# Second layer of a two-layer attention kernel: projecting queries and keys for two pairs of sequences at once

### Which function is being tuned?

```python
def attention(q, k, v, mask):                       # 16 heads of 16 features
    scores = jnp.einsum('bhqd,bhkd->bhqk', q, k) / jnp.sqrt(jnp.float32(HD))
    scores = scores * mask - 10000.0 * (1.0 - mask)
    probs = jax.nn.softmax(scores, axis=-1)
    return jnp.einsum('bhqk,bhkd->bhqd', probs, v)

x = _L0_xattn_ref(x, ctx_2048, ...)
ln_out = layernorm(x, ln1_s, ln1_b)
q, k, v = jnp.split(ln_out @ w_qkv + b_qkv, 3, axis=-1)
ctx = merge_heads(attention(split_heads(q), split_heads(k), split_heads(v), ltor_mask))
x = x + ctx @ w_ao + b_ao
q = layernorm(x, ln2_s, ln2_b) @ w_q + b_q
k, v = jnp.split(encoder_states @ w_kv + b_kv, 2, axis=-1)
ctx = merge_heads(attention(split_heads(q), split_heads(k), split_heads(v), cross_mask))
x = x + ctx @ w_co + b_co
return x + gelu(layernorm(x, ln3_s, ln3_b) @ w1 + b1) @ w2 + b2
```

### What does the change do?

Queries and keys of the self attention, and keys of the cross attention, are projected for two pairs (256 tokens) with one set of matmuls, every second step. The normalized tokens of two pairs and the context tokens of two pairs are transposed together, and have their own buffers, two deep. The queries of the cross attention and all values stay by the pair. The value bias is multiplied by the output weights once and added to the output bias, so `yh` and `yl` are each one operation without a bias. The normalized tokens `xc` are made by GpSimd instead of VectorE. The exponentials of the last two rows of heads move to the start of the next half, one group before `yh` and one behind it; the second projection part and half of the transposes of the probabilities stand between the transposes of `yn` and the output projection on TensorE. All steps are written out, without a loop.

```diff
-        with eng.Fori(5, NP - 1) as i:
-            step(i)
...
+        for i in range(FIRST, LAST + 1):
+            for stage in halves(i):
+                half(i, *stage)
+            after(i)
...
+        def norm(o, p):                                   # GpSimd
...
+            nc.gpsimd.tensor_scalar(o.xc[:, 0 if o.cross else p % 2], x1[:, p], o.mv[:, 0:1], o.rstd[:],
+                                    ALU.subtract, ALU.mult).then_inc(o.done["xc"], 1)
...
-                for g in range(G):
-                    nc.scalar.activation(o.yh[:, g], Y[:, g * TOK:(g + 1) * TOK], ACT.Identity,
-                                         bias=obias[:, 2 * G + g:2 * G + g + 1]).then_inc(o.done["yh"], 1)
+                nc.scalar.copy(o.yh[:].rearrange("p g t -> p (g t)"), Y[:, 0:G * TOK]).then_inc(o.done["yh"], 1)
...
+                nc.vector.tensor_tensor(o.yl[:].rearrange("p g t -> p (g t)"), Y[:, 0:G * TOK],
+                                        o.yh[:].rearrange("p g t -> p (g t)").bitcast(F32), ALU.subtract
+                                        ).then_inc(odone["yl"], 1)
...
-                nc.vector.scalar_tensor_tensor(o.xc[:], x1[:, f1], o.mv[:, 0:1], o.rstd[:].broadcast_to([P, D]),
-                                               ALU.subtract, ALU.mult).then_inc(odone["xc"], 1)
...
+            if i == 0:                                    # TensorE: the value bias through the output weights
+
+                for n, (bias, raw) in enumerate(((bias1, w.ao), (bias2, w.co))):
+                    for g in range(G):
+                        last = mm(Y[:, n * D:(n + 1) * D], bias[:, 2 * G + g:2 * G + g + 1].broadcast_to([P, TOK]),
+                                  raw[:, g], start=(g == 0), stop=(g == G - 1))
+                last.then_inc(s_bo, 1)
+                pe.wait_ge(s_lo, 7)
+                pe.wait_ge(s_bof, 2)
...
+        def self_product(m, d, kt, base):
+
+            cols = slice(m * P, (m + 1) * P)
+            return three(QK[:, base:base + 2 * TOK], wqkv_hi[:, kt, cols], wqkv_lo[:, kt, cols],
+                         SELF.hh[:, d % 2, kt], SELF.hl[:, d % 2, kt], kt)
+
+        def cross_q(m, kt):
+            cols = slice(m * P, (m + 1) * P)
+            return three(QK[:, m * TOK:(m + 1) * TOK], wcq_hi[:, kt, cols], wcq_lo[:, kt, cols],
+                         CROSS.hh[:, 0, kt], CROSS.hl[:, 0, kt], kt)
+
+        def cross_k(d, g, kt):
+            cols = slice(g * P, (g + 1) * P)
+            return three(QK[:, D:2 * D], wkv_hi[:, kt, cols], wkv_lo[:, kt, cols], ctxh[:, d % 2, kt], ctxl[:, d % 2, kt],
+                         kt)
...
+            projections(i, a, f2, True)
+            if pair(b2) is not None:
 
                 pe.wait_ge(o.done["yn"], b2 + 1)
                 for g in range(G):
                     last = nc.tensor.transpose(Y[:, g * TOK:(g + 1) * TOK], o.yn[:, g * P:(g + 1) * P], ident[:])
                 last.then_inc(o.done["yT"], 1)
...
+            projections(i, a, f2, False)
+            if pair(b1) is not None:
+                transpose_p(i, a, b1, 0)
+            if pair(b2) is not None:
+
+                pe.wait_ge(o.done["yl"], b2 + 1)
...
+                for g in range(G):
+                    last = three(VO[:, D:2 * D], o.yh[:, g], o.yl[:, g], hi[:, g], lo[:, g], g)
+                last.then_inc(o.done["o"], 1)
+            if pair(b1) is not None:
+                transpose_p(i, a, b1, 1)
```

More of the change, by code:

```diff
@@ L838, in at, with pair, count, halves @@
[L838 to L850, removed]
+    ND = NP // 2
+    FIRST, LAST = -1, NP + 3
+    def pair(p):
+        return p if 0 <= p < NP else None
+    def count(n, top=NP):
+        return max(0, min(n, top))
+    def halves(i):
+        yield SELF, CROSS, i, i - 1, i - 2, i - 3, i - 4
+        yield CROSS, SELF, i - 2, i - 3, i + 3, i, i - 1
@@ new lines, in norm_pairs, with self_double, ctx_double, q_double @@
+    def norm_pairs(i, o):
+        if o.cross:
+            return [i - 2] if pair(i - 2) is not None else []
+        return [0, 1, 2] if i == FIRST else [i + 3] if pair(i + 3) is not None else []
+    def self_double(i):
+        d = 0 if i == FIRST else (i + 2) // 2 if i % 2 == 0 else None
+        return d if d is not None and 0 <= d < ND else None
+    def ctx_double(i):
+        return (i + 1) // 2 if i % 2 == 1 and (i + 1) // 2 < ND else None
+    def q_double(i):
+        d = 0 if i == 0 else (i + 1) // 2 if i % 2 == 1 else None
+        return d if i >= 0 and d is not None and d < ND else None
@@ L858, in load @@
             wait(sp, CROSS.done["masked"], 2 * p)
             wait(sp, s_ma, p)
[L860 to L861 removed]
+            sp.dma_start(m_cross[:], cross_mask[p * 2:p * 2 + 2, 0].rearrange("n q k -> (n q) k")).then_inc(s_cm, 16)
+        load_ctx(0)
+        load_ctx(1)
+        load_mask(0)
         w_mlp.load(sp)
[L863 to L865 removed]
+        for d in range(1, ND):
+            load_ctx(2 * d)
+            load_ctx(2 * d + 1)
+            if d >= 2:
+                load_mask(2 * d - 3)
+                load_mask(2 * d - 2)
@@ L867, in _ @@
+        for p in range(2 * ND - 3, NP):
+            load_mask(p)
     @block.gpsimd
@@ L893, in after, with half @@
                 pool.wait_ge(s_const, 7)
-        def half(a, f2, b1, f1, sm, b2):
-            done, o = a.done, other(a)
+            if i == 0:
+                pool.wait_ge(s_bof, 2)
+        def norm(o, p):
+            pool.wait_ge(o.done["veps"], p + 1)
+            wait(pool, o.done["xc"], p)
+            nc.gpsimd.tensor_tensor(o.rstd[:], o.veps[:], neghalf[:], ALU.pow).then_inc(o.done["rstd"], 1)
+            pool.wait_ge(o.done["rstd"], p + 1)
+            wait(pool, o.done["transposed"], p if o.cross else p // 2)
+            nc.gpsimd.tensor_scalar(o.xc[:, 0 if o.cross else p % 2], x1[:, p], o.mv[:, 0:1], o.rstd[:],
+                                    ALU.subtract, ALU.mult).then_inc(o.done["xc"], 1)
+        def half(i, a, o, f2, b1, f1, sm, b2):
+            done = a.done
             def add_mask(j):
@@ L903, in add_mask @@
                 nc.gpsimd.tensor_tensor(part, part, bc(term[:], 1, 8), ALU.add).then_inc(o.done["mask_added"], 1)
-            if sm is not None:
+            if pair(sm) is not None:
                 add_mask(0)
[L907 to L911, removed]
+            for p in norm_pairs(i, o):
+                norm(o, p)
+            if pair(sm) is not None:
                 add_mask(1)
@@ L916, in half @@
                                         ).then_inc(o.done["shifted"], 1)
-            if f2 is not None and a.cross:
+            if pair(f2) is not None and a.cross:
                 pool.wait_ge(s_cm, 16 * (f2 + 1))
@@ L952, in after, with exps @@
                 split_high(nc, raw, hi, scale).then_inc(w_mlp.high, 1)
[L954 to L957, removed]
+        def exps(a, p, r):
+            act.wait_ge(a.done["nmax"], 2 * p + 2)
+            for h in range(2 * G):
+                last = nc.scalar.activation(a.t[:, r, h], a.t[:, r, h], ACT.Exp, bias=a.nmax[:, r, h:h + 1])
+            last.then_inc(a.done["exp"], 1)
@@ new lines, in self_high, with half @@
+        def self_high(d):
+            act.wait_ge(SELF.done["transposed"], d + 1)
+            wait(act, SELF.done["v"], 2 * (d - 1))
+            wait(act, SELF.done["k"], d - 1)
+            nc.scalar.copy(SELF.hh[:, d % 2].rearrange("p k t -> p (k t)"), T).then_inc(SELF.done["hh"], 1)
+        def half(i, a, o, f2, b1, f1, sm, b2):
+            done, bias = a.done, (bias2 if a.cross else bias1)
+            if pair(b1) is not None:
+                exps(a, b1, 2)
+            if pair(b2) is not None:
@@ L965, in half @@
+            if pair(b1) is not None:
+                exps(a, b1, 3)
+            if a.cross and pair(f2) is not None:
+                act.wait_ge(done["q"], f2 + 1)
+                wait(act, done["k"], count(i))
                 wait(act, done["s"], f2)
                 for g in range(G):
-                    nc.scalar.activation(a.qs[:, g], QK[:, g * TOK:(g + 1) * TOK], ACT.Identity, bias=bias[:, g:g + 1],
+                    nc.scalar.activation(a.qs[:, 0, g], QK[:, g * TOK:(g + 1) * TOK], ACT.Identity, bias=bias[:, g:g + 1],
@@ L968, in half @@
                                          scale=SCALE1).then_inc(done["qs"], 1)
-            if b1 is not None:
+            d = q_double(i)
+            if not a.cross and d is not None:
+                act.wait_ge(done["q"], d + 1)
+                wait(act, done["s"], 2 * (d - 1))
+                for g in range(G):
+                    nc.scalar.activation(a.qs[:, d % 2, g], QK[:, 2 * g * TOK:2 * (g + 1) * TOK], ACT.Identity,
+                                         bias=bias[:, g:g + 1], scale=SCALE1).then_inc(done["qs"], 1)
@@ L975, in half @@
                                    SP[:, 2 * j:2 * j + 2, HALF:]).then_inc(done["pT"], 1)
[L976 to L979, removed]
+            if o.cross and pair(f1) is not None:
```

(212 more changed lines are left out.)

166 lines of the change are left out of this document (71 added, 95 removed).

### What did one profiled run look like?

The page is one execution under the profiler, slowest core; times in us unless marked ns, Lnnn a source line. Parts: engine busy times, 40 slices in busy tenths (PEclk is TensorE's granted clock), DMA queues, the critical chain, the costliest instruction groups (busy, mean ns, idle before and its releaser), DMA issues. The chain is left out here.

```text
span 894.3 us, 29924 instructions
## 1 busy us (share of the span) xinstructions
PE 820.5 (92%) x11592; PEld 722.6 (81%) x11592; DVE 590.2 (66%) x1265; ACT 492.9 (55%) x1065; POOL 344.4 (39%) x442
## 2 busy tenths in 40 slices
PE   5799999999999999999976799999999987759998
PEld 5478888888888888888866688888888886659997
DVE  2577777777777777776434688888888854345552
ACT  1255555555565555555423378777777763444552
POOL 2213344343434433334232466666656642210111
PEclk9999999999999999999965799999999975569999
DMA  5211100111111011100030000000000000000001
GB/s 162 58 32 33 32 15 21 32 32 32 32 32 27 10 30 32 32 9 9 10 108 1 7 11 16 8 12 10 9 13 7 10 15 3 1 1 12 25 23 37
DMA packets 31726, 22.42 MB, mean 25 GB/s; under 512 B 13776, under 2 KB 30800, under 8 KB 31632
## 3 DMA queue, kind: packets, MB, share of 16 engines
q1 hardware_dynamic: 31632, 21.04, 8.3%
HBM read 18.67 MB, written 2.10 MB: 23 GB/s over the span
## 5 line engine op out<-in xcount | busy, mean ns | idle before, releaser
L408 DVE TENSOR_REDUCE nmax<-banks 128x4 f32<-128x1024 f32 x128 | 156.4, 1222 | 59.1 <-PE banks L533 58.8
L333 ACT ACTIVATE pt<-banks 128x1024 f32<-128x1024 f32 x128 | 131.1, 1024 | 114.1 <-PE banks L574 114.1
L590 PE MATMUL banks<-vw,pt 128*64 128x65 f32 x4096 | 147.6, 225 | 0.0
L590 PEld LDWEIGHTS banks<-vw,pt 128*64 128x64 f32 x4096 | 129.8, 138 | 17.1 <-ACT pt L333 0.2
L568 PE MATMUL banks<-qh,ch 64*128 64x256 f32 x512 | 91.6, 329 | 0.5 <-ACT pt L333 0.2
L568 PEld LDWEIGHTS banks<-qh,ch 64*128 64x128 f32 x512 | 53.8, 185 | 33.7 <-issue 30.5
L574 PE MATMUL banks<-nm,first_row 64*128 64x256 f32 x512 | 78.7, 279 | 0.0
L572 PE MATMUL banks<-ql,ch 64*128 64x256 f32 x512 | 78.5, 279 | 0.0
L570 PE MATMUL banks<-qh,cl 64*128 64x256 f32 x512 | 78.4, 278 | 0.0
L319 ACT ACTIVATE qh<-banks,qbias 128x512 fp32r<-128x512 f32 x64 | 44.1, 690 | 56.4 <-PE banks L521 56.4
L233 POOL TENSOR_TENSOR rstd<-veps,neghalf 128x2 f32<-128x2 f32 x16 | 11.3, 704 | 157.0 <-DVE veps L392 157.0
(11 more groups left out here) (241 smaller groups left out, 2367.5 us busy)
## 6 DMA issues: line engine op xcount, KB each, us to landing
xd<-in_x SPq DMA_DIRECT2D x32, 128.0 KB, 2.8
cd<-in_ctx SPq DMA_DIRECT2D x32, 128.0 KB, 2.7
xp<-in_x SPq DMA_DIRECT2D x16, 128.0 KB, 2.1
ctx_tokens<-in_ctx SPq DMA_DIRECT2D x16, 128.0 KB, 2.0
w_raw<-in_L_xattn_w SPq DMA_DIRECT2D x2, 1024.0 KB, 6.9
out<-mlp_result SPq DMA_DIRECT2D x8, 256.0 KB, 2.2
nm<-nmaxt SPq DMA_DIRECT2D x64, 4.0 KB
w_qkv_raw<-in_L_xattn_w_qkv SPq DMA_DIRECT2D x1, 768.0 KB, 4.6
```

The source lines that it names most:

```text
L333: nc.scalar.activation(pt[:, slot:slot + 2].rearrange("p e t q -> p e (t q)"), T, ACT.Exp).then_inc(s_exp, 1)
L408: nc.vector.tensor_reduce(out=nmax[:, n, :, j], in_=M.rearrange("p e (t k) -> p e t k", t=QT), op=ALU.max, axis=AX.X, negate=True).then_in ...
L590: last = mm(Y[d % 2][half * 64:half * 64 + 64, at:at + C0 + 1], pt[:, d % 2 * 2 + e, kt, queries:queries + 64], vw[:, p.par, n, kt, 2 * j ...
```

### How fast was the old version?

| what | value |
|---|---|
| time, median of 3 runs | 896.1 us (892.57 to 897.39) |
| profiled execution, its time / its span | 896.03 us / 894.3 us |
| busy in the whole span: TensorE, VectorE, ScalarE, GpSimd | 92%, 66%, 55%, 39% |
| mean granted TensorE clock | 0.941 of full speed |
| busy TensorE, 430 to 480 us of the span (change of phase) | 38.27 of 50 us, granted clock 0.76 |
| busy TensorE, 520 to 700 us (steady steps of the second phase) | 171.26 of 180 us, granted clock 1.00 |
| busy TensorE, 740 to 770 us (last steps of it) | 22.64 of 30 us, granted clock 0.61 |

### Did it help?

Run time went up by 4.0%.

| kernel | median, us (lowest to highest) | ratio to the kernel before, 95% interval |
|---|---|---|
| before | 896.36 (892.57 to 897.39) | |
| changed | 932.49 (924.11 to 933.26) | 1.0397 [1.0355, 1.0439] |

The change makes the kernel 4.0% slower. The span of the profiled execution went from 894.3 to 931.6 us, that is by 37.3 us. The residual addition of the self attention (`x`, on VectorE) runs once per pair, so its first and last start tell where the time went. The next two fences are the instructions of that line, in the kernel before and in the changed one: count, lengths in ns, first and last start in us.

The account below looks back on a forecast made before the run. TensorE was taken to bound the second phase's steady steps. A step of 14.4 us saves 2.0 us, 26 us over some 13 full steps, and the ramp returns 2: 896 - 26 + 2 = 872 us, between 858 and 888 us.

Parts of the forecast that it names:

- the one from 13.8 us of TensorE's work to a step of 14.4 us: Second phase, steady steps: TensorE needs about 13.8 us, no other engine reaches that, so a 14.4 us step saves 2.0 us.
- TensorE sets the pace, so what leaves its program leaves the step.: Second phase, steady steps: matmuls cover 15.59 of 16.40 us on TensorE, so work removed there should shorten the step.
- The doubled projections take 1.8 us per step off TensorE, which then needs 13.8 us.: Self queries and keys, cross keys: half of 36 matmuls per pair go, 2.0 to 2.2 us, taken as 1.8.
- Probability transposes between the transposes of the attention output `yn` and the output projection take about 0.3 us of waiting off.: Before the output projection: transposes fill its `yl` wait; with one operation replacing two, about 0.3 us more may go.
- One `yh` and one low part `yl` instead of two each shorten the wait for `yl`.: Output projection's `yl` wait, 0.3 us each in 11 steps: one operation replaces two, sharing the about 0.3 us gain.
- VectorE and GpSimd have room.: Steady steps: VectorE loses two `xc`, falling to about 11 to 12 us; GpSimd takes them, staying near 12.5 us.
- The ramp gives back about 2 us.: Start of the phase: three GpSimd normalizations, the bias product and an earlier wait for weights add 2 us.
- The time behind the last `x`: The drain at the end: bound by latency, it was to change by little.
- The way to a slower end: Steady steps: doubled stages and GpSimd's longer queue open waits above 2.5 us, clock falls, about 915 us; slower 0.06.

### Why was the prediction wrong?

The main cause of the loss is the place of one operation in VectorE's order. The residual addition `x`, which reads the output projection out of PSUM, moved behind the masked keys `kz` on VectorE, so TensorE waits up to 2.03 us for it before it may project the values into the same bank. With these waits the granted clock falls from 1.00 to 0.50 for 10 to 14 us, every second step. With `x` ahead of `kz` again and nothing else changed, the kernel took 898.82 us instead of 932.49, with the clock at 1.00 in all steady steps.

The step that failed is the one from 13.8 us of TensorE's work to a step of 14.4 us. It leaves 0.6 us per step in which TensorE does nothing, since the new order was taken only to remove waits; a wait for `x` stands in the sum at nothing, without a reason. In 540 to 700 us, the steady steps, TensorE was idle for 23.6 of 160 us, that is 2.7 us of a step of 18.49 us, 13.5 of the 23.6 in waits for `x`, and at a clock of 0.86 in the mean its work took 15.8 us per step instead of 13.8. Of the 60 us between forecast and measurement the place of `x` accounts for 33.7. With `yh`, the high part of the attention output, and the transposes of the probabilities put back in their old places too, the kernel took 879.57 us, another 19.3 us less. The 7.6 us that are left are terms that were mis-sized.

- *TensorE sets the pace, so what leaves its program leaves the step.* True of the kernel before, where 152.10 of 160 us were covered. (The 16.40 us taken for a step were too long: `x` comes every 16.17 us, 15.37 of them covered, and not 15.59 of 16.40.) The wrong step was to carry it over: the changed order made a chain of waits through ScalarE, VectorE and TensorE the limit. In 540 to 700 us the busiest engine was covered for 136.38 of 160 us only.
- *The doubled projections take 1.8 us per step off TensorE, which then needs 13.8 us.* Right in mechanism, somewhat too large, and hidden. With the order put back and the doubling kept, TensorE is covered for 150.96 of 160 us at full clock, that is 0.9435 x 14.76 = 13.9 us per step, against 15.37 us before, 1.4 us less. That kernel took 879.57 us, inside the range that had been forecast for the changed one, with a step of 14.76 us, 1.4 us less than before, where 14.4 us and 2.0 us less had been forecast.
- *Probability transposes between the transposes of the attention output `yn` and the output projection take about 0.3 us of waiting off.* It was overlooked that, where they stood, behind the output projection, they covered the time that VectorE needs for `x`. Moving four of the eight ahead left 0.60 us of cover where there had been 1.03. At the same time two `kz`, 1.40 us, had been put ahead of `x`; the prediction looked at what each engine had to do and not at who reads the result next. The wait for `x`, absent in 540 to 700 us before, became 13.5 us in 12 places. With `x` alone put ahead of `kz` it was still 9.0 us, in 19 places but none above 0.7 us; with the transposes and `yh` put back too it was 0.2 us. What the transposes did by themselves was not tried.
- *One `yh` and one low part `yl` instead of two each shorten the wait for `yl`.* In 540 to 700 us the wait of the self projection, 3.8 us before, is gone, but that of the cross projection grew from 3.3 to 7.1 us, so in sum nothing was won. The operation itself did get cheap (0.37 us for `yh`), but a group of four exponentials of 1.05 us had been put ahead of it on ScalarE. That group alone does not explain it: with `x` put ahead of `kz` and the group left where it was, the wait for `yl` was 2.0 us. In the timeline of ScalarE of the changed kernel:

```profile
657.12 1.05 ACT L995 ACTIVATE self_t<-self_t,self_nmax 128x64 f32<-128x64 f32 x4
658.19 0.37 ACT L1011 CAST cross_yh<-banks 128x256 fp32r<-128x256 f32 x1
```

- *VectorE and GpSimd have room.* Right: with the order put back VectorE is covered, in the same stretch, for 121.19 of 160 us, 11.2 us per step (11 to 12 forecast), GpSimd for 128.69, 11.9 us per step (about 12.5 forecast). Room in the mean says nothing of when one operation is done.
- *The ramp gives back about 2 us.* Mis-sized: the first `x` of the self attention comes 9.5 us later. Three of the waits of TensorE up to there, in the changed kernel, and half of the product of the value bias and the output weights (the other half is as long):

```profile
PE banks L1389 <- POOL self_xc L927: 6.5, 2, 4.4
PE banks L1245 <- DVE w_co_low L774: 2.6, 1, 2.6
PE banks L1245 <- DVE w_ao_low L774: 2.5, 1, 2.5
```

```profile
L1228 PE MATMUL banks<-w_ao_raw,bias_self 128*128 128x256 f32 x4 | 1.9, 631 | 0.0
```

  The product takes 3.8 us, and the two waits for the low parts of the weights 5.1 us; the waits for the normalized tokens `xc` before the first projections are 6.5 us where they had been 5.3 us. The time behind the last `x`, forecast to change by little, got 7.0 us shorter, for a reason that stays open, so both together cost 2.5 us. That the sum did not fail here is luck.
- *The way to a slower end: open waits above 2.5 us per step, a lower clock, 915 us.* This is what happened, with a chance of 0.06 given to it and 17 us too small. Its source was named wrongly, as the doubled stages and GpSimd's longer queue: with both kept and the order put back the kernel took 879.57 us, and with the changed order and only `xc` taken back from GpSimd 969.95 us.

### What carries over to other kernels?

When work is taken off the busiest engine, look at each buffer that it has to get back, and at what stands ahead of the reader of that buffer on the reader's engine: an operation that somebody waits for belongs ahead of those that are needed later. Work that seems to stand in the way on the busy engine may be the cover of somebody else's latency; before it is moved, find what it covers. A wait of TensorE costs more than its length when the clock falls with it, so read the granted clock of short stretches behind each long wait, beside the waits themselves.

### What did the runs show of the hardware?

- Work that nobody needs made the kernel faster: dummy transposes in the waits took the time from 932.49 to 915.39 us, with the granted clock at 1.00 instead of 0.86 in 540 to 700 us.
- In the changed kernel each wait of 1.75 to 2.03 us went with 10 to 14 us at 0.50, while waits of up to 0.7 us, 19 of them for `x` in 160 us, were followed by none in the kernel with `x` ahead of `kz`. The length of a wait alone does not decide it: with `xc` back on VectorE two waits of 2.05 us left the clock at 1.00 up to the next long wait, 7.4 us later, and with the whole order put back one of 1.48 us was followed by 3.4 us at 0.50.
- The same `xc` on VectorE, 128 partitions by 256, took 0.48 us with GpSimd idle, 0.81 to 0.93 us where it started inside a GpSimd mask addition (the steady steps of the kernel before), and 1.59 us where it started just ahead of one (with `xc` put back on VectorE). On GpSimd it took 1.23 us. So the price of this operation was not a fixed one.
- A projection matmul with 128 columns started 0.11 to 0.12 us before the next, one with 256 columns 0.12 us, and halving their number showed as 1.4 us less of TensorE per step (15.37 to 13.9 us) once the order let it.
